# Row maxima by half batches, with new unit tables, in a cross-attention and ternary FFN block

## The chip, the cores and the metric

The program runs on all eight cores of one Trainium2 chip, with no exchange between them: each core takes two of the sixteen batches. The metric is device time in microseconds of the slowest core, as the median of several runs. One further execution of the kernel before was recorded by the hardware profiler; the rows below are from its slowest core, core 7.

## The reference

Cut to what matters (16 batches, 100 queries, 361 keys, model width 512, 16 query heads on 4 key-value groups, head width 32, hidden width 2048):

```python
q = layernorm(x) @ Wq                      # 16 heads
k, v = ctx @ Wk, ctx @ Wv                  # 4 groups
scores = q k^T / sqrt(32) + slope_h * (key - query);  masked by key
x = x + (softmax(scores) @ v) @ Wo
w = ternary_quant(w_gate_up), ternary_quant(w_proj)   # groups of 64: q = clip(round(w/mean|w|), -1, 1) * mean|w|
gate, up = layernorm(x) @ w_gate_up^T
h = silu(gate) * up
x = x + rms_norm(h) @ w_proj^T
```

## The kernel before

**Two streams of work share the engines.** One is the chain of the block: layernorm, query, key and value products, attention, output product, layernorm, FFN. The other is the quantization of the FFN weights on the chip, in 24 units of 128 x 1024 weights. A unit goes through: a fetch from HBM issued by GpSimd (`fetch`, L256, two units each); absolute values on ScalarE ("size", L339); group sums on TensorE (L729); their copy to SBUF on ScalarE ("scale", L348); and up to six numbered steps on VectorE: guard (L490), above (L498), keep (L505), signed (L469), less (L477) and, for two units only, ready (L483). GpSimd then adds the finished correction to the weights in memory by an accumulating DMA (`add`, L267). Fetches and adds share GpSimd's DMA queue, in the order of issue. A ring of six buffers holds a unit's values, so "above" of unit u waits for the add of unit u-6.

**How far each engine has come with the units at each point of the chain is written out by hand** in tables: `DVE_AT` and `DVE_FFN` count VectorE's steps (six to a unit, 150 in all), `SIZE_AT`, `SCALE_AT`, `SIZE_FFN` and `SCALE_FFN` count units on ScalarE, the `PE_` tables count units on TensorE, and the `FETCH_` tables count fetches. Every engine runs its own list strictly in order, so a unit put ahead of an operation of the chain delays that operation when its own input is late.

**The attention of one batch.** `select_to` (TensorE, L798) and `selected` (ScalarE, L375, L377) put the query and key rows of each group into operands `qst` and `kst`. `rows` (L821) makes the scores of two heads, queries by keys, in a pair of PSUM banks; `maxima` (VectorE, L612) takes the negated maximum of each query, 8 of these per batch. `turn_maxima` (TensorE, L829) transposes a batch's 16 x 100 maxima, `split_maxima` (VectorE, L617 to L621) cuts them into a high and a low f16 part, and the SyncE queue writes each part as one row of `qst` (L241). Then `cols` (L843) makes the scores again, keys by queries, with the maximum already subtracted by the matmul; there are 12 of these per batch (3 key tiles, 4 groups), alternating between PSUM banks 4 and 5. `exp` (ScalarE, L382) takes the exponential of each. `attend` (L855), once for each key tile, multiplies by the values and by ones (the sums of the softmax): 4 groups each, in 32 columns of the array each. `sums_out` copies both results out on ScalarE, `turn_sums` and `reciprocals` invert the sums, `spread` and `attended` multiply them in, and `project` (output product, L736) follows.

In the kernel before, `cols` of batch 0 waits until all its eight maxima are taken and both rows have landed; the first five `rows` of batch 1 stand ahead of it (`LEAD`). On TensorE the whole of `attend` for batch 1 stands behind the last `cols`.

## Time and profile before

| | us |
|---|---|
| median of 3 runs | 153.2 (151.88 to 153.24) |
| profiled execution, device time | 150.88 |
| its span on core 7, first to last instruction | 149.2 |
| spans of the eight cores | 145.5 to 149.2 |

The device time has 1.7 us around the span of the slowest core. Engines: PE is TensorE's matmuls, PEld its weight loads, DVE is VectorE, ACT is ScalarE, POOL is GpSimd, SP is SyncE; a q behind a name is that engine's DMA queue. A time in a row is in us from the span's start. PEclk is the granted clock of TensorE as a share of 2.4 GHz, so 0.50 is 1.2 GHz.

### The profile page before, as it was taken

To read this page: it belongs to the slowest core of one execution; us is meant where nothing else is said; L and a number is where in the kernel's file an instruction comes from. 1 tells how busy PE (TensorE), PEld (TensorE's weight loads), DVE (VectorE), ACT (ScalarE), POOL (GpSimd) and SP (SyncE) were. 2 spreads that over 40 slices of the span, in tenths; PEclk is the share of its full clock that TensorE was granted. 3 is DMA by queue.
4 is the path that set the end of the run, shared out by engine and by line. 5 is a ranking of instruction groups with operands and counts; after the bars stand their busy time and mean duration, and the time that the engine had idled before them with its cause. 6 is when DMAs were issued, how large, how long until landed. Compare 5 with 4: busy or idle time off the path is not lost.

```text
span 149.2 us, 2170 instructions; the slowest of 8 cores (145.5 to 149.2 us)
## 1 busy us (share of the span) xinstructions
PE 114.6 (77%) x772; PEld 72.3 (48%) x772; DVE 108.8 (73%) x209; ACT 85.2 (57%) x139; POOL 40.5 (27%) x61
## 2 busy tenths in 40 slices
PE   0038985999676654679886999965999999799980
PEld 0017973688343321322122343424899778578740
DVE  0617718379999995589800975988999999999640
ACT  3057037594769972487668827239879964733200
POOL 6480052009610200013200220063204287252020
PEclk9999997799999999755899599999999999999997
DMA  3999999999999999904600340034406449986003
GB/s 91 207 297 238 193 266 212 205 274 175 182 207 193 160 145 200 167 16 77 124 10 0 69 76 0 0 68 73 75 0 116 70 80 197 186 138 111 8 0 110
DMA packets 8887, 18.71 MB, mean 125 GB/s; under 512 B 972, under 2 KB 1810, under 8 KB 8620
## 3 DMA queue, kind: packets, MB, share of 16 engines
q0 software_dynamic: 7168, 13.03, 51.8%
q1 hardware_dynamic: 1708, 5.55, 12.3%
q8 instruction: 6, 0.10, 0.2%
q14 instruction: 5, 0.04, 0.1%
HBM read 17.14 MB, written 0.41 MB: 118 GB/s over the span
## 4 chain that ended last, share of the span: by engine, by line
PE 43%; DVE 24%; DMA 15%; ACT 9%; issue 4%; POOL 2%; SPq 1%; ACTq 0%; POOLq 0%
PE ps L736 17%; DMA w_ffn<-in_w_all 9%; PE ps L855 8%; PE ps L975 6%; DVE mx L612 5%; DVE qd L505 4%; PE ps L843 4%; DMA qst<-mrow 4%; DVE qd L477 3%; PE ps L729 3%; DVE qd L498 3%; DVE qd L469 3%; ACT big L382 3%; DMA xs<-in_x 2%; ACT qs L348 2%
## 5 line engine op out<-in xcount | busy, mean ns | idle before, releaser
L267 POOL DMA_DIRECT2D w_ffn<-qd x22 | 20.5, 1001 | 58.5 <-DVE qd L477 54.2
L348 ACT ACTIVATE qs<-ps 128x1024 bf16<-128x1024 f32 x24 | 24.5, 1020 | 14.0 <-PE ps L729 13.9
L729 PE MATMUL ps<-qa,block 128*128 128x512 bf16 x48 | 15.4, 404 | 17.1 <-ACT qa L333 10.0
L339 ACT ACTIVATE qa<-w_ffn 128x1024 bf16<-128x1024 bf16 x23 | 23.4, 1056 | 7.1 <-DMA w_ffn<-in_w_all 7.1
L736 PE MATMUL ps<-ctx_s,w_ffn 128*128 128x200 f16 x256 | 23.3, 249 | 1.1 <-DVE ctx_s L641 0.9
L736 PEld LDWEIGHTS ps<-ctx_s,w_ffn 128*128 128x128 bf16 x256 | 22.0, 98 | 3.1 <-issue 1.8
L382 ACT ACTIVATE big<-ps 128x400 f32<-128x400 f32 (+1 forms) x24 | 11.0, 502 | 9.9 <-PE ps L843 9.7
L498 DVE TENSOR_TENSOR qd<-qa,qs 128x1024 bf16<-128x1024 bf16 x24 | 16.3, 680 | 0.1
L505 DVE TENSOR_TENSOR qd<-qd,qs 128x1024 bf16<-128x1024 bf16 x24 | 16.3, 679 | 0.1
L477 DVE TENSOR_TENSOR qd<-qd,w_ffn 128x1024 bf16<-128x1024 bf16 x24 | 16.3, 678 | 0.1
L469 DVE SCALAR_TENSOR_TENSOR qd<-w_ffn,qd 128x512 uint32<-128x512 uint32 x24 | 16.3, 679 | 0.0
L612 DVE TENSOR_REDUCE mx<-ps 100x2 f32<-100x722 f32 x16 | 13.8, 900 | 3.4 <-PE ps L821 3.2
L975 PE MATMUL ps<-w_ffn,big 128*100 128x512 bf16 x64 | 14.8, 379 | 0.0
L729 PEld LDWEIGHTS ps<-qa,block 128*128 128x128 bf16 x48 | 3.8, 98 | 22.2 <-issue 11.8
L843 PE MATMUL ps<-qst,kst 103*128 103x400 f16 (+1 forms) x24 | 9.1, 431 | 4.3 <-DMA qst<-mrow 2.5
L490 DVE TENSOR_SCALAR qs<-qs 128x1024 bf16<-128x1024 bf16 x24 | 10.1, 419 | 2.0 <-ACT qs L348 2.0
L256 POOL DMA_DIRECT2D w_ffn<-in_w_all x11 | 8.2, 807 | 8.4 <-DMA ctx_s<-in_ctxT 8.4
L975 PEld LDWEIGHTS ps<-w_ffn,big 128*100 128x100 bf16 x64 | 7.8, 125 | 5.3
L821 PE MATMUL ps<-kst,qst 101*100 101x361 f16 x32 | 7.8, 331 | 2.7 <-DVE mx L612 1.9
L306 POOL DMA_DIRECT2D ctx_s<-ctx_s x6 | 5.3, 881 | 15.2 <-ACT ctx_s L443 10.2
L433 ACT ACTIVATE ctx_s<-ps 128x200 f32<-128x200 f32 x16 | 5.3, 335 | 6.0 <-PE ps L736 6.0
L736 PE MATMUL ps<-z1T,wq_s 128*128 128x200 f32 x32 | 8.0, 419 | 0.7 <-ACT z1T L357 0.7
(84 smaller groups left out, 156.1 us busy)
## 6 DMA issues: line engine op xcount, KB each, us to landing
w_ffn<-in_w_all POOLq DMA_DIRECT2D x11, 512.0 KB, 18.3
w_ffn<-qd POOLq DMA_DIRECT2D x22, 256.0 KB, 4.1
ctx_s<-in_ctxT SPq DMA_DIRECT2D x2, 722.0 KB, 16.6
ctx_s<-ctx_s POOLq DMA_DIRECT2D x6, 200.0 KB, 3.3
wq_s<-in_wq SPq DMA_DIRECT2D x1, 1024.0 KB, 10.3
wo_s<-in_wo SPq DMA_DIRECT2D x1, 1024.0 KB, 10.2
big<-in_w_all SPq DMA_DIRECT2D x1, 512.0 KB, 7.2
xs<-in_x SPq DMA_DIRECT2D x2, 200.0 KB
```

Of the source, the lines that this page charges most:

```text
L267: pool.dma_start(w_ffn[:, u, :], qd[:, u % RING, :], accum_op=ALU.add).then_inc(w_acc[u % RING], 16)
L339: A(qa[:, u % RING, :], w_ffn[:, u, :], ACT.Abs, scale=2.0).then_inc(abs_done, 1)
L348: A(qs[:, u % RING, :], ps_scale, ACT.Copy).then_inc(scale_done, 1)
L382: A(probs[0:KEYS[t], b, t, g, :], ps[0:KEYS[t], 4 + i % 2, 0:QW], ACT.Exp).then_inc(exp_done, 1)
L469: V.scalar_tensor_tensor(out=d, in0=w_ffn[:, u, :].bitcast(U32), scalar=SIGNS, in1=d, op0=ALU.bitwise_and, op1=ALU.bitwise_or).then_inc(si ...
L477: V.tensor_tensor(d, d, w_ffn[:, u, :], ALU.subtract).then_inc(less_done, 1)
L498: V.tensor_tensor(qd[:, u % RING, :], qa[:, u % RING, :], qs[:, u % RING, :], ALU.is_gt).then_inc(above_done, 1)
L505: V.tensor_tensor(qd[:, u % RING, :], qd[:, u % RING, :], qs[:, u % RING, :], ALU.mult).then_inc(kept_done, 1)
L612: V.tensor_reduce(mx[0:SQ, b, 2 * n:2 * n + 2], ps[0:SQ, bank:bank + 2, 0:SK], AX.X, ALU.max, negate=True).then_inc(max_done, 1)
L729: last = nc.tensor.matmul(ps[:, e, :], block64[:, :], qa[:, u % RING, e * 512:(e + 1) * 512], start=True, stop=True)
L736: last = nc.tensor.matmul(dst, left, right, start=(i == 0), stop=(i == len(pairs) - 1))
L975: last = nc.tensor.matmul(ps[0:SQ, 6 + b, :], h[:, 2 * j + mm, b * SQ:(b + 1) * SQ], w_ffn[:, proj_unit(j), mm * D:(mm + 1) * D], start=(j ...
```

## The change

Each batch's maxima are handled in two halves of eight heads (groups 0 and 1, then 2 and 3). There are four `turn_maxima`, four `split_maxima` and eight row DMAs (half as long each) instead of two, two and four. The turned maxima go to bank 2 instead of bank 6, and `rows` of batch 0 stay in banks 2 and 4, those of batch 1 in banks 2 and 6. The order of `cols`, `exp` and `attend` is now half by half: for each half three key tiles of two groups. `attend` takes two groups; its sums go to the array's other two column groups, so that the four products of a call still use four different ones. `LEAD` is 2, and `rows` come ahead of `cols` in the loop. Three half products of batch 1 stand between its `cols`, and `sums_out(0)` stands behind exponential 17 instead of behind the last. The residual of batch 0 comes ahead of `attended(1)`. The first fetch is issued after the first layernorm, and four fetches wait for the value weights instead of three for the first context. All tables are new.

```diff
-ROW_BANKS = [2, 4, 2, 4, 2, 4, 2, 4] + [2, 4, 2, 6, 2, 6, 2, 6]
-LEAD = 5
+ROW_BANKS = [2, 4, 2, 4, 2, 4, 2, 4] + [2, 6, 2, 6, 2, 6, 2, 6]
+LEAD = 2
+SUMS_OUT = 17
...
-DVE_AT = {"z1": 0, "mask": 6, "rowk": 12, "q": 13, "k0": 25, "k1": 32, "r0": 34, "r1": 37, "r2": 43, "r3": 43, "r4":
-          44, "m0": 44, "r5": 42, "r6": 42, "r7": 44, "m1": 63, "rs0": 71, "o0": 78, "rs1": 81, "o1": 82, "x0": 86,
-          "x1": 86, "z": 87, "zl": 97}
-DVE_FFN = [84, 99, 93, 105, 105, 111, 111, 117, 120, 124, 126, 137, 139, 145, 145, 150]
-SIZE_AT = {"z0": 1, "z1": 4, "q": 5, "k0": 8, "v0": 8, "k1": 8, "v1": 8, "s2": 8, "s3": 9, "s4": 11, "s5": 11, "s6":
-           12, "s7": 12, "cols": 13, "e3": 13, "e7": 13, "e11": 13, "e15": 14, "e19": 14, "pv0": 17, "pv1": 19, "zh":
-           20}
-SCALE_AT = {"z0": 1, "z1": 3, "q": 4, "k0": 4, "v0": 5, "k1": 6, "v1": 6, "s2": 8, "s3": 8, "s4": 8, "s5": 8, "s6": 8,
-            "s7": 8, "cols": 10, "e3": 11, "e7": 11, "e11": 12, "e15": 12, "e19": 12, "pv0": 13, "pv1": 17, "zh": 18}
-SIZE_FFN = [19, 21, 21, 21, 21, 22, 22, 24, 24, 24, 24, 24, 24, 24, 24, 24]
-SCALE_FFN = [14, 15, 15, 18, 19, 20, 20, 20, 21, 22, 22, 22, 24, 24, 24, 24]
-PE_AT = {"z0": 1, "z1": 1, "qa": 2, "q": 3, "k0": 4, "v0": 5, "k1": 5, "v1": 6, "cols": 7, "sums0": 12, "a0": 13,
-         "a1": 13, "s0": 13, "a2": 14, "sums1": 14, "w0": 14, "s1": 15, "w1": 17, "zt": 18}
-PE_ROWS = [4, 7, 8, 8, 8, 8, 8, 9, 9, 9, 10, 10, 11]
-PE_COLS = [0, 5, 5, 6, 10, 12, 12, 12, 12, 12, 12, 12]
-PE_PV = [6, 10, 13]
-PE_FFN = [14, 18, 18, 18, 19, 20, 20, 21, 21, 22, 22, 23, 24, 24, 24, 24]
-FETCH_AT = {"start": 0, "z": 4, "c0": 7, "c1": 5}
-FETCH_WITH = [5, 6, 12, 12, 12, 12, 12, 12, 12, 12, 12, 12, 12, 12, 12, 12, 12, 12, 12, 12, 12, 12]
-RSTD_WITH = (11, 12)
-SQUARES_WITH = [2, 14, 15, 15, 18, 21, 23]
+DVE_AT = {"z1": 0, "mask": 2, "rowk": 5, "q": 13, "k0": 19, "k1": 28, "r0": 28, "r1": 35, "r2": 38, "r3": 38, "r4":
+          40, "m0": 40, "r5": 40, "r6": 40, "r7": 40, "m1": 58, "rs0": 68, "o0": 77, "rs1": 77, "o1": 77, "x0": 86,
+          "x1": 86, "z": 86, "zl": 93}
+DVE_FFN = [92, 95, 97, 105, 108, 112, 114, 121, 122, 130, 132, 140, 140, 146, 149, 150]
+SIZE_AT = {"z0": 1, "z1": 2, "q": 4, "k0": 4, "v0": 4, "k1": 6, "v1": 6, "s2": 6, "s3": 7, "s4": 7, "s5": 7, "s6": 11,
+           "s7": 12, "cols": 12, "e3": 12, "e7": 12, "e11": 13, "e15": 13, "e19": 13, "pv0": 13, "pv1": 18, "zh": 18}
+SCALE_AT = {"z0": 0, "z1": 2, "q": 2, "k0": 3, "v0": 3, "k1": 5, "v1": 5, "s2": 5, "s3": 6, "s4": 6, "s5": 6, "s6": 7,
+            "s7": 9, "cols": 9, "e3": 11, "e7": 11, "e11": 12, "e15": 13, "e19": 13, "pv0": 13, "pv1": 17, "zh": 17}
+SIZE_FFN = [20, 21, 21, 22, 22, 23, 24, 24, 24, 24, 24, 24, 24, 24, 24, 24]
+SCALE_FFN = [17, 17, 17, 18, 19, 20, 20, 21, 22, 22, 23, 24, 24, 24, 24, 24]
+PE_AT = {"z0": 0, "z1": 1, "qa": 1, "q": 1, "k0": 2, "v0": 2, "k1": 4, "v1": 5, "cols": 7, "sums0": 10, "a0": 11,
+         "a1": 11, "s0": 11, "a2": 11, "sums1": 13, "w0": 14, "s1": 15, "w1": 17, "zt": 17}
+PE_ROWS = [6, 6, 6, 6, 6, 7, 8, 8, 8, 8]
+PE_COLS = [9, 9, 9, 10, 11, 12, 12, 12, 12, 12, 11, 11]
+PE_PV = [4, 13, 13]
+PE_FFN = [16, 18, 18, 18, 18, 19, 20, 21, 22, 22, 23, 24, 24, 24, 24, 24]
+FETCH_AT = {"start": 0, "z": 2, "wq": 2, "wk": 2, "c0": 0, "wv": 6, "c1": 7}
+FETCH_WITH = [8, 12, 12, 12, 12, 12, 12, 12, 12, 12, 12, 12, 12, 12, 12, 12, 12, 12, 12, 12, 12, 12]
+RSTD_WITH = (13, 13)
+SQUARES_WITH = [4, 14, 14, 16, 19, 21, 22]
...
-            for b in range(B):
-
+            for i in range(2 * B):
+
+                b, part = i // 2, i % 2
                 for half, done in ((0, mh_done), (1, ml_done)):
-                    sp.wait_ge(done, b + 1)
-                    sp.dma_start(qst[ROW_MAX + half:ROW_MAX + half + 1, b, :, :], mrow[:, b, half, :]
-                                 ).then_inc(m_rd[b], 16)
+                    sp.wait_ge(done, i + 1)
+                    sp.dma_start(qst[ROW_MAX + half:ROW_MAX + half + 1, b, 2 * part:2 * part + 2, :],
+                                 mrow[:, b, part, half, :]).then_inc(m_rd[i], 16)
...
-            for b in range(B):
-                pool.wait_ge(ctx_ld[b], 16)
-                fetch_to(FETCH_AT[f"c{b}"])
+            for name, landed in (("wq", wq_ld), ("wk", wk_ld), ("c0", ctx_ld[0]), ("wv", wv_ld), ("c1", ctx_ld[1])):
+                pool.wait_ge(landed, 16)
+                fetch_to(FETCH_AT[name])
...
-            def exp(b, t, g):
-                i = (b * KT + t) * G + g
+            def exp(i):
+                b, part, t = i // (KT * G), i // (KT * 2) % 2, i // 2 % KT
+                g = 2 * part + i % 2
                 act.wait_ge(col_ps, i + 1)
                 A(probs[0:KEYS[t], b, t, g, :], ps[0:KEYS[t], 4 + i % 2, 0:QW], ACT.Exp).then_inc(exp_done, 1)
 
             def sums_out(b):
-                act.wait_ge(pv_done, (b + 1) * KT)
+                act.wait_ge(pv_done, (b + 1) * 2 * KT)
...
+            maxima(0, 0, 2)
+            quant_to(DVE_AT["r0"])
+            maxima(0, 2, 4)
+            quant_to(DVE_AT["r1"])
+            maxima(0, 4, 6)
+            split_maxima(0, 0)
+            quant_to(DVE_AT["r2"])
+            maxima(0, 6, 8)
+            quant_to(DVE_AT["r3"])
+            maxima(1, 0, 2)
+            split_maxima(0, 1)
             quant_to(DVE_AT["r4"])
+            maxima(1, 2, 4)
             quant_to(DVE_AT["m0"])
+            maxima(1, 4, 6)
             quant_to(DVE_AT["r5"])
+            split_maxima(1, 0)
             quant_to(DVE_AT["r6"])
+            maxima(1, 6, 7)
             quant_to(DVE_AT["r7"])
             maxima(1, 7, 8)
+            split_maxima(1, 1)
...
+                if bank == 6:
+                    pe.wait_ge(sel_out, 2 * B * G)
+                if i in (6, 10, 14):
+                    pe.wait_ge(mc_done, (i - 2) // 4)
...
+            def turn_maxima(b, part):
+                i = 2 * b + part
+                pe.wait_ge(max_done, min(4 * i + 5, NH))
+                nc.tensor.transpose(ps[0:NH // 2, 2, 0:SQ],
+                                    mx[0:SQ, b, part * NH // 2:(part + 1) * NH // 2], ident[0:SQ, 0:SQ]
...
-            def attend(b, t):
-
-                pe.wait_ge(exp_done, (b * KT + t + 1) * G)
+            def attend(b, part, t):
+
+                pe.wait_ge(exp_done, ((2 * b + part) * KT + t + 1) * 2)
                 if t == 0:
                     pe.wait_ge(max_done, NH)
-                    pe.wait_ge(mc_done, B)
+                    if b:
+                        pe.wait_ge(mc_done, 2 * B)
                 n = KEYS[t]
-                for bank, left in ((6 - 4 * b, None), (7 - 4 * b, onesf[0:n, 0:DH])):
-                    for g in range(G):
-                        last = nc.tensor.matmul(ps[g * DH:(g + 1) * DH, bank, 0:QW],
+                for bank, left, side in ((6 - 4 * b, None, 0), (7 - 4 * b, onesf[0:n, 0:DH], 2)):
+                    for g in (2 * part, 2 * part + 1):
+                        at_g = (g ^ side) * DH
+                        last = nc.tensor.matmul(ps[at_g:at_g + DH, bank, 0:QW],
...
-                if n % 2:
-                    i = n // 2 + 2
-                    select_to(i // G, i % G)
+                if n == 5:
+                    turn_maxima(0, 0)
+                if n < 2 * G - 2:
+                    select_to((n + 2) // G, (n + 2) % G)
                 quant_to(PE_ROWS[n])
             for n in range(LEAD):
-                if n < 2:
-                    select_to(1, n + 2)
-                if n == 2:
-                    turn_maxima(0)
                 rows(1, n)
+                if n == 1:
+                    turn_maxima(0, 1)
                 quant_to(PE_ROWS[HALF + n])
             quant_to(PE_AT["cols"])
             for i in range(KT * G):
-                cols(0, i)
                 if i < HALF - LEAD:
                     rows(1, LEAD + i)
-                elif i == HALF - LEAD:
-                    turn_maxima(1)
+                if LEAD + i == 5:
+                    turn_maxima(1, 0)
+                if i == HALF - LEAD:
+                    turn_maxima(1, 1)
+                cols(i)
                 quant_to(PE_COLS[i])
             for t in range(KT):
-                attend(0, t)
+                attend(0, 0, t)
+                attend(0, 1, t)
                 quant_to(PE_PV[t])
-                for g in range(G):
-                    cols(1, t * G + g)
-            turn_sums(0)
-            quant_to(PE_AT["sums0"])
-            attend(1, 0)
-            quant_to(PE_AT["a0"])
-            attend(1, 1)
-            quant_to(PE_AT["a1"])
+                for i in range(2):
+                    cols(KT * G + 2 * t + i)
+            for t in range(KT):
+                for i in range(2):
+                    cols(KT * (G + 2) + 2 * t + i)
+                attend(1, 0, t)
+                quant_to(PE_AT[f"a{t}"])
+                if t == 0:
+                    turn_sums(0)
+                    quant_to(PE_AT["sums0"])
             spread(0)
             quant_to(PE_AT["s0"])
-            attend(1, 2)
-            quant_to(PE_AT["a2"])
+            for t in range(KT):
+                attend(1, 1, t)
```

`fetch(0)` is the fetch of unit 1, which was issued first of all on GpSimd before. VectorE's list after the last half is `reciprocals(0)`, `attended(0)`, `reciprocals(1)`, `residual(0)` with its statistics, `attended(1)`, `residual(1)`, with quantization between them by the tables.

## Rows read from the trace of the kernel before

**Rows 1.** The page's engine line: busy us (share) xinstructions of each engine.

```profile
PE 114.6 (77%) x772; PEld 72.3 (48%) x772; DVE 108.8 (73%) x209; ACT 85.2 (57%) x139; POOL 40.5 (27%) x61
```

**Rows 2.** Busy time by stretches: stretch, length, each engine, PEclk, DMA share, GB/s.

```profile
50.00:54.00 4.00, 2.59 (x14) 1.49 (x15) 3.94 (x7) 3.39 (x7) 0.85 (x1) 1.00 1.07 152
...
58.00:61.00 3.00, 0.55 (x4) 0.47 (x5) 0.23 (x1) 0.17 (x1) 0.00 (x0) 1.00 1.14 205
...
66.00:72.00 6.00, 5.54 (x23) 1.38 (x22) 6.00 (x12) 3.61 (x7) 1.69 (x2) 0.50 0.48 87
...
76.00:82.00 6.00, 4.52 (x32) 1.70 (x36) 0.11 (x1) 4.21 (x10) 0.00 (x0) 1.00 0.00 0
...
129.00:136.00 7.00, 7.00 (x68) 6.03 (x67) 7.00 (x15) 3.00 (x6) 3.09 (x4) 1.00 0.82 145
```

**Rows 3.** The chain that ended last, in order of time: start, us, what.

```profile
7.24 13.78 DMA w_ffn<-in_w_all
...
24.93 3.88 PE ps L736 x8
...
37.89 1.02 ACT qs L348
...
49.95 0.60 DVE qd L505
50.55 0.34 DVE qs L490
...
54.28 0.21 DVE mrow L619
...
55.15 5.25 DMA qst<-mrow
...
68.97 2.83 PE ps L855 x16
...
73.57 1.48 PE ps L855 x16
...
94.62 3.69 PE ps L736 x8
...
145.01 0.75 DVE xs L711
```

**Rows 4.** The timeline, merged: start, us, engine, line, operation, idle before it.

```profile
39.23 0.51 ACT L375 ACTIVATE qst<-ps 96x400 f16<-96x400 f32 x1
...
41.02 1.73 DVE L612 TENSOR_REDUCE mx<-ps 100x2 f32<-100x722 f32 x2 [0.30 <-PE ps L821]
...
60.83 1.47 ACT L382 ACTIVATE big<-ps 128x400 f32<-128x400 f32 x3 [3.61 <-PE ps L843]
...
73.50 0.88 PE L855 MATMUL ps<-big,v_s 128*32 128x400 f32 x8
...
74.20 0.85 PE L855 MATMUL ps<-big,onesf 128*32 128x400 f32 x8
...
74.99 0.51 PE L843 MATMUL ps<-qst,kst 103*128 103x400 f16 x2
...
78.89 1.86 ACT L382 ACTIVATE big<-ps 105x400 f32<-105x400 f32 x4 [1.69 <-PE ps L843]
...
88.47 0.50 ACT L386 ACTIVATE z1T<-ps 128x400 f32<-128x400 f32 x1 [3.18 <-PE ps L855]
...
103.59 4.28 PE L736 MATMUL ps<-ctx_s,w_ffn 128*128 128x200 f16 x48 [0.86 <-DVE ctx_s L641]
```

**Rows 5.** Who waited for whom: us in total, times, longest.

```profile
DVE rsum L626 <- PE ps L864: 8.0, 1, 8.0
ACT qa L339 <- DMA w_ffn<-in_w_all: 7.1, 1, 7.1
```

**Rows 6.** DMAs, us from issue to landing: the add of unit 0; rows of maxima.

```profile
DMA to landing us min/median/max: 18.2/18.2/18.2
...
DMA to landing us min/median/max: 2.1/3.9/5.2
```

More of the change, by code:

```diff
@@ L200, in xattn_ffn @@
         hh_done, hl_done, proj_ps, y_done = many("hh_done hl_done proj_ps y_done")
-        x_ld, ctx_ld, krow_ld, qaux_ld, m_rd, y_st = (
-            [sem(f"{n}{b}") for b in range(B)] for n in "x_ld ctx_ld krow_ld qaux_ld m_rd y_st".split())
+        x_ld, ctx_ld, krow_ld, qaux_ld, y_st = (
+            [sem(f"{n}{b}") for b in range(B)] for n in "x_ld ctx_ld krow_ld qaux_ld y_st".split())
+        m_rd = [sem(f"m_rd{i}") for i in range(2 * B)]
         wq_ld, wk_ld, wv_ld, wo_ld = many("wq_ld wk_ld wv_ld wo_ld")
@@ L417, in _ @@
             for i in range(B * KT * G):
-                exp(i // (KT * G), i // G % KT, i % G)
+                exp(i)
                 if i % G == G - 1 and i < B * KT * G - 1:
                     units(f"e{i}")
-            sums_out(0)
-            units("pv0")
+                if i == SUMS_OUT:
+                    sums_out(0)
+                    units("pv0")
             sums_out(1)
@@ L644, in z_low @@
                                        op0=ALU.mult, op1=ALU.subtract).then_inc(zl_done, 1)
-            for n in range(4):
-                maxima(0, 2 * n, 2 * n + 2)
-                quant_to(DVE_AT[f"r{n}"])
-            maxima(1, 0, 1)
+            maxima(0, 0, 2)
[9 more added lines that the diff above has]
+            split_maxima(0, 1)
             quant_to(DVE_AT["r4"])
-            split_maxima(0)
+            maxima(1, 2, 4)
             quant_to(DVE_AT["m0"])
-            maxima(1, 1, 3)
+            maxima(1, 4, 6)
             quant_to(DVE_AT["r5"])
-            maxima(1, 3, 5)
+            split_maxima(1, 0)
             quant_to(DVE_AT["r6"])
-            maxima(1, 5, 7)
+            maxima(1, 6, 7)
             quant_to(DVE_AT["r7"])
             maxima(1, 7, 8)
-            split_maxima(1)
+            split_maxima(1, 1)
             quant_to(DVE_AT["m1"])
@@ L667, in _ @@
             quant_to(DVE_AT["rs1"])
+            residual(0)
+            statistics(B)
+            aggregate(B)
+            quant_to(DVE_AT["o1"])
             attended(1)
-            quant_to(DVE_AT["o1"])
-            for b in range(B):
-                residual(b)
-                statistics(B + b)
-                aggregate(B + b)
-                quant_to(DVE_AT[f"x{b}"])
+            quant_to(DVE_AT["x0"])
+            residual(1)
+            statistics(B + 1)
+            aggregate(B + 1)
+            quant_to(DVE_AT["x1"])
             for b in range(B):
```

45 lines of the change are left out of this document (22 added, 23 removed).

## The prediction, made before the changed kernel had run

> **What bounds the kernel now.** I read the page's engine line first: of the span of 149.2 us TensorE is busy 114.6 and VectorE 108.8 [rows 1], so neither fills the span, and the question is where each is idle. The table by stretches answers it [rows 2]. From 129 to 136 both are busy all the time, and the first FFN product starts at 103.59 [rows 4]: from there the FFN is a full pipeline of 41.4 us, to the last output at 145.01 [rows 3]. Ahead of it are two holes on VectorE: 0.23 us of work in 58 to 61 and 0.11 in 76 to 82. The waits name the second: 8.0 us for the transposed softmax sums [rows 5]. The chain, read in order of time, says what stands behind both [rows 3]. The rows of maxima of batch 0 are ready at 54.28 and land at 55.15 + 5.25 = 60.40; only then can the exponentials start (60.83, after ScalarE had been idle 3.6 us [rows 4]). The last exponential of batch 1 ends at 78.89 + 1.86 = 80.75, then all products of batch 1 with the values follow, and its sums leave PSUM only at 88.47 [rows 4]. So the middle is a latency chain (maxima, DMA, exponentials, products) with VectorE's quantization waiting beside it. In the start ScalarE waits 7.1 us for raw weights of units 2 and 3 [rows 3, 5] with chain work queued behind, and the key product after that wait takes 3.88 us for 8 matmuls [rows 3].
>
> **The change, in the order of time.** I lay the new order along the instruction lists, each step at the end of its last input, with durations of the rows: a VectorE step 0.60 (guard 0.34) [rows 3], a maximum 1.73/2 = 0.87, an exponential 1.86/4 = 0.46 [rows 4], a scale on ScalarE 0.95 from start to start (1.02 recorded [rows 3]), a size about as much.
>
> *Start.* Units 2 and 3 leave the query stage: their sums now stand behind the second key product, so TensorE goes from the query product straight to the first key product. The fetch of unit 1 leaves the time of the query weights' load. I place the query product at about 11 to 19, keys and values behind each other to 32, and the first selection copy at 35.0 against 39.23 [rows 4]. VectorE, with 28 steps done instead of 32, reaches its first maximum at 38.3 against 41.02 [rows 4]. The bound is what the raw loads do: no gain at all if units 2 to 5 land 3 us later than now, 2.7 us if they don't.
>
> *First half of batch 0.* From 38.3: six maxima 5.2, the steps of 28 to 34 3.4, turn and copy 0.5. The high part is ready at 47.4 against 54.28 [rows 3]. With the same 5.25 us in the loaded queue (lowest 2.1, highest 5.2 [rows 6]) both parts are there at 53.3. A faster landing gives nothing: `cols` 0 stands behind `rows` of batch 1, pair 2, which needs the second split, and that I place at 53.4. So `cols` 0 at 53.7 against 60.4, and, with one scale ahead of it on ScalarE, the first exponential at 55.5 against 60.83.
>
> *VectorE to its last split.* 16 maxima 13.8, four splits of three small operations (0.2 each [rows 3], 0.72 together) 2.9, the steps of 28 to 40 5.5, a wait of 1.1 for scale 6 (four sizes stand ahead of it on ScalarE), and 1.3 of turns: 24.6, so 62.9. The two extra splits cost 1.4 and lie on this path; the hole at 58 to 61 pays for them. The added wait in this list is "above" of unit 6 at 53.9. It needs the add of unit 0, which the new order puts behind fetch 7 in GpSimd's queue instead of behind fetch 6. In the kernel before it lands 18.2 us after issue, at 43.5 [rows 6]; one fetch more of 1.05 MB, at 205 GB/s of the loaded queue [rows 2], is 5.1, which puts it at 48.6. It is covered by 5 us. Behind it on VectorE would be all maxima of batch 1 from pair 2 on, and TensorE and ScalarE wait for those.
>
> *Exponentials.* Those of batch 0 run at the pace of the maxima until 61.6, with scales 9 and 10 (1.9) between them, and end at 65.4. Those of batch 1 take 5.6 for twelve, 3 of sizes and scales, 1.0 for the copies of batch 0's sums, 1.1 of handshake: 76.1 against 80.75.
>
> *Behind them* only three half products are left (half of 1.48 each [rows 3]) and the spread of batch 0 (0.7): 78.9 against 88.47. This is the largest term: half of batch 1's products moved under the exponentials. Then turn 1.2, output product of batch 0 3.5, one unit's sums and the second spread 1.3. Here a new wait costs 1.3: unit 14's sums stand ahead of the second output product on TensorE and need scale 13, which ScalarE does behind five sizes (80.0 to 85.0). Second output product at 86.4 against 94.62 [rows 3], FFN at 95.2 against 103.6: **minus 8.4**.
>
> *Given back.* TensorE has 17 units summed instead of 18 by then, one of 0.43 more in the full stretch: plus 0.4. VectorE has 86 steps done instead of 87; its 64 steps at 2.75/6 and 8.3 for the hidden products make 37.6, under TensorE's 41.8, so it hides with 4.2 to spare. TensorE's clock: after the idle 58 to 60.4 the granted clock is 0.50 in 66 to 72 [rows 2], and the first product with the values takes 2.83 there against 1.48 later [rows 3]. The new order has a gap of 2.6 us too, at 43.4 to 46.0, where TensorE waits in the turn for the fifth maximum. I take one product at the low clock, plus 1.35; none is the lower bound, all of them the rival below. Sum: -8.4 + 0.4 + 1.4 = **-6.6 us**. On the profiled execution that is 150.88 - 6.6 = 144.3. That execution lies 2.3 under the median, so the forecast is 153.2 - 6.6 = **146.6**.
>
> **Rivals.** (1) TensorE stays at 1.2 GHz from its gap at 43.4 to 77. Three whole products cost 1.35 more each and three half ones 0.7, together 6 with the first already counted: 151.2. For it: the low clock of now holds through 66 to 72, with TensorE 5.54 of 6 us busy [rows 2]. Against it: in 50 to 54 the mix of `rows` and selections keeps it busy 2.59 of 4 us, and the clock is granted in full [rows 2].
> (2) The start doesn't move because raw weights land later, and VectorE enters the FFN ten steps behind, which uses up its 4.2 to spare: minus 6.6 plus 2.7 plus about 0.6: 149.9. Against it: the total loaded is the same.
> (3) More changes between full-width and 32-column products: six blocks of `attend` instead of three between `cols`. If the array has to run empty at each change, one costs at most about a pair of `cols`, 0.51 [rows 4]; six more changes are 3.1 us: 149.7. Against it: the trace shows no gap at such a change, as the sums' products from 74.20 on last 0.85 and the next `cols` begin at 74.99 [rows 4]. The Trainium skill, "TensorEngine Tiling (Array Packing)", section "Tiling Modes", says that changing the tiling mode drains TensorE; the rows bear no such price out, so I give this little chance.
> (4) Slower: the add of unit 0 lands late. If GpSimd's queue serves it only with the last raw loads (the DMA share is still 1.14 in 58 to 61 and 0.48 in 66 to 72 [rows 2], so about 62), the wait on VectorE at 53.9 grows to about 8 with the maxima queued behind it: 146.6 + 8 = 154.6. It decides from 53.9 on, microsecond for microsecond, and makes the kernel slower from about 60.5. Against it: now the add lands at 43.5, long before the end of the raw loads.
> (5) Slower too: half products don't share the array across two PSUM banks. Then each key tile costs 1.48 more, six times 8.9: 155.5. Against it: the products of the two banks overlap now, 73.50 + 0.88 against a start at 74.20 [rows 4].
> That the change doesn't do what it says I exclude: the waits on the four landings are separate.
>
> **How the numbers follow.** Forecast (144.6 to 148.8) 0.58; rival 1 0.13, rival 2 0.12, rival 3 0.04, rival 4 0.06, rival 5 0.07. The range takes in the forecast with no loss of clock and a gain of another 1.5 in handshakes (143.8), and rivals 1 to 3 up to 152.0; left out are the two slower ones and the ends. A measurement of this kernel tells 1% (1.5 us) from no change. Faster by over 1%: the forecast, rivals 2 and 3, half of rival 1: 0.78 after a little for the ends. Within 1%: the rest of rival 1 and parts of 2 and 3: 0.10. Slower: 0.12.
>
> **What would show it.** First maximum near 38, first `cols` near 54, last exponential near 76, second output product near 86, first FFN product near 95, and an FFN of 41 to 42 us. VectorE's holes at 58 and 76 gone, one of some 2 us at 71. A long wait of "above" for an add before 60 is rival 4; products with the values of more than 1.5 us a key tile at PEclk 1.00 are rival 5, at 0.50 rival 1. I am wrong if the exponentials of batch 1 end near 80 after all, or if the FFN grows by what the attention saves.

## The result, and the profile after

| | before | after |
|---|---|---|
| median, us (4 runs each, same chip) | 152.78 (151.88 to 153.24) | 147.19 (146.54 to 148.64) |
| ratio, 95% interval | | 0.9654 [0.9562, 0.9746] |
| profiled execution, device time, us | 150.88 | 147.62 |
| its slowest span, us | 149.2 (core 7) | 145.9 (core 6) |

The kernel is faster by 3.5%; timed again beside the experiments it had the ratio 0.9653 [0.961, 0.9696]. The forecast was 146.6. In some groups of runs the cores of one half of the chip had a lower granted clock throughout an execution; the ratios leave those out, and where too few others remained no ratio is given and only the undisturbed cores are read.

The head of the page after, beside [rows 1]: busy times have hardly moved, the span is shorter by 3.3 us. The last line is the granted clock in tenths, in 40 slices of 3.65 us.

```profile
span 145.9 us, 2187 instructions; the slowest of 8 cores (142.3 to 145.9 us)
...
PE 115.3 (79%) x774; PEld 74.5 (51%) x774; DVE 110.5 (76%) x215; ACT 84.7 (58%) x139; POOL 40.2 (28%) x61
...
PEclk9999999888899985699999999955999999999999
```

Two dents stand in the clock line, the first at 54 to 60, the second at about 95 to 102. The first was there before, at 62 to 72 (of this [rows 2] shows 66 to 72); the second is new on this core.

The timeline of after, core 6 (start, us, engine, line, operation, idle before it), at the steps that the prediction placed, beside [rows 4]:

```profile
49.93 0.43 DVE L496 TENSOR_SCALAR qs<-qs 128x1024 bf16<-128x1024 bf16 x1 [1.87 <-ACT qs L352]
...
54.83 0.67 DVE L504 TENSOR_TENSOR qd<-qa,qs 128x1024 bf16<-128x1024 bf16 x1
...
55.14 0.54 PE L865 MATMUL ps<-qst,kst 103*128 103x400 f16 x1
...
64.83 0.25 DVE L628 TENSOR_TENSOR mrow<-mc,mrow 8x100 f16<-8x100 f32 x1
...
75.58 0.26 DVE L634 RECIPROCAL rsum<-ps 100x16 f32<-100x16 f32 x1 [2.27 <-PE ps L888]
...
77.03 0.90 ACT L387 ACTIVATE big<-ps 105x400 f32<-105x400 f32 x2 [0.38 <-PE ps L865]
...
80.76 0.51 ACT L391 ACTIVATE z1T<-ps 128x400 f32<-128x400 f32 x1 [2.83 <-PE ps L879]
```

| step, us | predicted | measured |
|---|---|---|
| first selection copy | 35.0 | 35.38 |
| first maximum | 38.3 | 38.58 |
| first `cols` | 53.7 | 55.14 |
| first exponential | 55.5 | 57.48 |
| last split ends | 62.9 | 65.08 |
| last exponential ends | 76.1 | 77.93 |
| sums of batch 1 leave PSUM | 78.9 | 80.76 |
| second output product | 86.4 | 88.04 |
| first FFN product | 95.2 | 97.12 |
| FFN, first product to last on TensorE | 41.8 | 44.60 |

The new order is all there. The waits of after (who waited for whom: us in total, times, longest) answer to [rows 5]:

```profile
DVE qs L496 <- ACT qs L352: 9.8, 4, 5.3
...
DVE rsum L634 <- PE ps L888: 2.3, 1, 2.3
...
ACT qa L343 <- DMA w_ffn<-in_w_all: 5.7, 1, 5.7
```

VectorE's 8.0 us before the reciprocals are 2.3, and ScalarE's 7.1 for raw weights 5.7; VectorE's longest waits are now for scales. The chain of after, in order of time, has three whole key tiles of values at 1.48 each (the first is shown), as at full clock in [rows 3], and later the FFN:

```profile
66.75 1.48 PE ps L879 x16
...
88.04 3.45 PE ps L754 x8
...
97.12 5.12 PE ps L754 x32
```

**Where the time came from.** From span start to the first FFN product: 103.59 to 97.12, minus 6.47. From there to TensorE's last FFN product: 41.38 to 44.60, plus 3.22. Together minus 3.25; the two profiled executions differ by 3.26. These are the slowest cores of two executions; by the medians over the eight cores of each, the first FFN product comes 5.9 earlier (101.65 to 95.73) and the FFN is 2.7 longer. The 5.12 us in the chain is the first 32 FFN products. The same 32 took 2.91 on core 4 of the same execution, and the stretches (length, TensorE busy, granted clock, DMA share, GB/s) of core 6 and then core 4 show why:

```profile
58.00:60.00 2.00, 2.00 (x8) 0.50 1.12 201
...
93.00:95.00 2.00, 1.19 (x7) 0.97 0.00 0
95.00:97.00 2.00, 0.83 (x4) 0.50 0.00 0
...
99.00:101.00 2.00, 2.00 (x14) 0.50 0.60 105
```

```profile
95.00:97.00 2.00, 1.17 (x14) 1.00 0.03 8
97.00:99.00 2.00, 1.95 (x22) 1.00 0.19 35
```

On core 6 the grant falls to 0.50 (1.2 GHz) at about 95, while TensorE waits for the layernorm ahead of the FFN, and the FFN begins in it. On core 4 it stays at 1.00 (2.4 GHz), and its FFN takes 42.39 from first to last product. The excess on core 6, 44.60 - 42.39 = 2.21, is the difference of the first 32 products, 5.12 - 2.91 = 2.21. On the six other cores the grant falls behind the same wait, but only about 1 us after the FFN's first product; there these 32 take 4.50 to 4.57 and the FFN 44.04 to 44.05. Before, the FFN followed a like wait and took 41.37 or 41.38 on five of eight cores; on cores 1, 4 and 5 the grant stood at 0.50 in 100 to 102, and it took 41.62 to 43.07. The fall came on three cores there and comes on seven now.

### The profile page after: what moved, and what is told of

It reads as the page before. It is cut to its first block, busy times and chain, and to the rows that moved or that the text cites. A ratio compares the mean times of both kernels' runs of the same rounds, so it can differ in the third digit from the quotient of the medians.

```text
span 145.9 us, 2187 instructions; the slowest of 8 cores (142.3 to 145.9 us)
## 1 busy us (share of the span) xinstructions
PE 115.3 (79%) x774; PEld 74.5 (51%) x774; DVE 110.5 (76%) x215; ACT 84.7 (58%) x139; POOL 40.2 (28%) x61
## 3 DMA queue, kind: packets, MB, share of 16 engines
q1 hardware_dynamic: 1708, 5.55, 12.6%
## 4 chain that ended last, share of the span: by engine, by line
PE 57%; ACT 16%; DVE 13%; DMA 6%; issue 4%; SPq 1%; POOL 1%; ACTq 0%; DVEq 0%
PE ps L754 29%; PE ps L1003 8%; ACT qa L343 6%; DMA wq_s<-in_wq 6%; PE ps L747 6%; ACT qs L352 5%; PE ps L879 4%; PE ps L865 3%; PE ps L841 3%; PE ps L816 2%; DVE mx L618 2%; DVE qd L475 2%; DVE qd L504 2%; DVE qd L511 2%; DVE qd L483 1%
## 5 line engine op out<-in xcount | busy, mean ns | idle before, releaser
L754 PE MATMUL ps<-ctx_s,w_ffn 128*128 128x200 f16 x256 | 25.3, 262 | 1.3 <-DVE ctx_s L649 1.3
L754 PEld LDWEIGHTS ps<-ctx_s,w_ffn 128*128 128x128 bf16 x256 | 23.7, 103 | 3.5 <-issue 1.6
L747 PE MATMUL ps<-qa,block 128*128 128x512 bf16 x48 | 16.1, 419 | 8.0 <-ACT qs L352 8.0
L747 PEld LDWEIGHTS ps<-qa,block 128*128 128x128 bf16 x48 | 4.3, 104 | 14.7 <-issue 13.7
L841 PE MATMUL ps<-kst,qst 101*100 101x361 f16 x32 | 9.2, 382 | 1.8 <-DVE mx L618 1.0
L760 PE MATMUL ps<-ident,zrow 100*128 100x100 f32 x16 | 3.3, 355 | 7.8 <-DVE zrow L542 7.7
L439 ACT ACTIVATE ctx_s<-ps 128x200 f32<-128x200 f32 x16 | 5.1, 335 | 7.4 <-PE ps L754 7.4
L879 PE MATMUL ps<-big,v_s 128*32 128x400 f32 (+1 forms) x48 | 9.4, 505 | 0.0
## 6 DMA issues: line engine op xcount, KB each, us to landing
ctx_s<-in_ctxT SPq DMA_DIRECT2D x2, 722.0 KB, 13.5
```

The source lines that it names most:

```text
L747: last = nc.tensor.matmul(ps[:, e, :], block64[:, :], qa[:, u % RING, e * 512:(e + 1) * 512], start=True, stop=True)
L754: last = nc.tensor.matmul(dst, left, right, start=(i == 0), stop=(i == len(pairs) - 1))
L879: last = nc.tensor.matmul(ps[at_g:at_g + DH, bank, 0:QW], v_s[0:n, b, t, g * DH:(g + 1) * DH] if left is None else left, probs[0:n, b, t, ...
```

## The experiments

The base is the changed kernel, run unchanged beside the second and the third group. It did not run beside the first group (`e1_fill`, `e2_same_columns`, `e3_both_halves`, `e4_products_last`), whose ratios are set against the result's 0.9654.

> The changed kernel once more, unchanged, beside the others, as their base on this chip: both theories expect a ratio to the kernel before of 0.955 to 0.975.

Measured: 146.04, ratio 0.9653 [0.961, 0.9696]. Seven cores have an FFN of 43.73 to 44.06, core 6 one of 42.39.

> The changed kernel unchanged, as base for the three fillers on the same chip: ratio 0.96 to 0.97 to the kernel before, FFN 43.7 to 44.6 us on every core whose granted clock falls before it and 42.4 on a core where it does not.

Measured: no ratio; on cores 4 to 7 the FFN takes 43.66 to 44.05.

**Filler products ahead of the FFN.** 33 products that nobody reads, of 128 x 200, go into bank 3 where TensorE waits between the second output product and the FFN:

```diff
+            quant_to(PE_AT["w1"] - 1)
+            fill(12)
             quant_to(PE_AT["w1"])
-            for b in range(B):
-                turn(B + b, 7 - b)
+            turn(B, 7)
+            fill(7)
+            turn(B + 1, 6)
+            fill(14)
```

> Adds 33 products of 128x200 that nobody reads, in the gaps of TensorE between the second output product and the first FFN product (12, 7 and 14 of them). My theory: the FFN gave back 2 to 3 us because TensorE idled there, and the granted clock was 0.50 over the first FFN products (the first pair took 4.5 to 5.1 us on seven cores, 2.9 on the one whose clock stayed at 1.00). With the gaps filled the clock stays at 1.00, the first pair takes 2.9, and the kernel is 1.5 to 2 us faster than the changed one: 145.2 to 145.7. Rival a: the clock falls whatever TensorE does there: no difference, 147.2, or 0.5 slower by the products themselves. Rival b: the pair is faster but the FFN waits for VectorE's or ScalarE's units instead and ends at the same time: the first pair 2.9, the time 147.2.

> The filler kernel of the first group once more, now beside the changed kernel. Theory A (the filler products keep TensorE's granted clock up ahead of the FFN and that is worth the 1.65 us of the FFN's length, 44.05 to 42.39): 1.65 us under the changed kernel, a ratio of 0.953 to 0.956. Rival B (the first filler run had a better chip; what the clock gives in the FFN is lost elsewhere): within 0.7 us of the changed kernel.

Measured, first time: 144.03, ratio 0.9545 [0.9477, 0.9613]; again on another chip: 144.63, ratio 0.9504 [0.9452, 0.9556], an interval that lies under that of the changed kernel. So the filler version beats both kernels. The timeline of the first, core 3, and its stretches on core 0:

```profile
93.95 1.37 PE L909 MATMUL ps<-select,block 128*128 128x200 f16 x14
95.40 2.91 PE L754 MATMUL ps<-ctx_s,w_ffn 128*128 128x200 f16 x32
...
105.87 0.59 PE L747 MATMUL ps<-qa,block 128*128 128x512 bf16 x2 [1.21 <-ACT qs L352]
...
111.89 0.59 PE L747 MATMUL ps<-qa,block 128*128 128x512 bf16 x2 [0.52 <-ACT qs L352]
```

```profile
93.00:95.00 2.00, 1.91 (x24) 1.00 0.03 8
95.00:97.00 2.00, 2.00 (x23) 1.00 0.61 109
```

The clock stays at 1.00, the 32 products take 2.91, and the FFN 42.38 or 42.39 on all sixteen cores of the two profiles. The second new cost is in the first fence too: two waits for scales inside the FFN (scale 18 ahead of the sums of unit 19, scale 20 ahead of those of unit 21), 1.21 + 0.52 = 1.73. That accounts for what is left over 41.38: the kernel before had waits of 0.27 and 0.88 in its FFN, so 0.58 more, and one unit's sums more at 0.43: 1.01, and 42.39 - 41.38 is 1.01.

**Only the last 14 of the filler products**, just ahead of the FFN; the other 19 are left out:

```diff
-            fill(12)
...
-            fill(7)
             turn(B + 1, 6)
             fill(14)
```

> Of the three groups of filler products only the last, 14 products just ahead of the first FFN product. Theory A (the clock falls in answer to the idle stretches after the second output product, ahead of these 14): the clock has fallen by then, the first 32 products of the FFN take 4 to 5.2 us as without filler, FFN 43.7 to 44.3 us, no faster than the changed kernel. Rival B (only what TensorE does in the last microseconds ahead of the FFN counts): first 32 products 2.91, FFN 42.4, as fast as the full filler.

Measured: no ratio; its fastest execution took 146.36, and the fastest of the changed kernel beside it 145.8. On cores 4 to 6 of the profile the first 32 products take 2.91 and the FFN 42.38. On core 7 the clock falls before the filler starts. Its timeline:

```profile
94.47 0.77 PE L760 MATMUL ps<-ident,zrow 100*128 100x100 f32 x4 [0.70 <-DVE zrow L542]
95.03 2.54 PE L909 MATMUL ps<-select,block 128*128 128x200 f16 x14
```

Here the 14 products themselves run at 1.2 GHz (2.54 against 1.37), and the FFN takes 42.76. So neither theory holds for all cores: the 14 were enough on three of four, and where the fall came first, some of its cost remained. The time of this version stays open.

**Sums back in the column groups of the value products.** The sums of a group go to the group's own 32 columns, as before the change:

```diff
-                for bank, left, side in ((6 - 4 * b, None, 0), (7 - 4 * b, onesf[0:n, 0:DH], 2)):
+                for bank, left, side in ((6 - 4 * b, None, 0), (7 - 4 * b, onesf[0:n, 0:DH], 0)):
...
-                                                rsum[0:SQ, b, a * G + (g ^ 2):a * G + (g ^ 2) + 1].to_broadcast([SQ, DH]),
+                                                rsum[0:SQ, b, a * G + g:a * G + g + 1].to_broadcast([SQ, DH]),
```

> Undoes one part of the change: the sums of a half go to the same two column groups of the array as the products with the values, not to the other two. My theory: products in different column groups overlap even when they write different PSUM banks, and the other two groups are what keeps a key tile at 1.48 us; without them a half takes 1.4 to 1.5 instead of 0.74, twelve halves 8.9 us more on TensorE, of which about 4.5 to 6 lie on the path (the three whole tiles of batch 0 behind each other, and the three last halves), so 151.5 to 153. Rival: the overlap comes from the order in which products are issued and not from the columns: no difference, 147.2.

Measured: 150.75, ratio 0.9956 [0.9908, 1.0004]. Against the changed kernel that is a loss of 4.6 us: the difference of the ratios, 0.9956 - 0.9654, times the 151.97 of the kernel before beside it. With the intervals of the two ratios put together (root of the sum of squares) it lies between 3.0 and 6.2; the next two are reckoned likewise. The timeline of core 0, a whole key tile of batch 0 and then half a tile of batch 1:

```profile
65.69 0.89 PE L879 MATMUL ps<-big,v_s 128*32 128x400 f32 x8
66.39 0.87 PE L879 MATMUL ps<-big,onesf 128*32 128x400 f32 x8
67.19 0.51 PE L865 MATMUL ps<-qst,kst 103*128 103x400 f16 x2
...
73.14 0.87 PE L879 MATMUL ps<-big,v_s 128*32 128x400 f32 x4
73.83 0.84 PE L879 MATMUL ps<-big,onesf 128*32 128x400 f32 x4
74.61 0.64 PE L888 MATMUL ps<-ident,z1T 128*100 128x128 f32 x4
```

A whole tile still takes 1.50 from start to start (65.69 to 67.19), since the two halves stand behind each other and fill four groups. A half tile alone takes 1.47 (73.14 to 74.61) instead of 0.81 (74.08 to 74.89 in the profile after): its values and sums no longer overlap. Six such halves at 0.66 more are 4.0 us, and the traces have it where it should be: from the last split to the last exponential 14.2 us against 12.85 in the profile after, and from there to the sums 5.34 against 2.83, 3.9 together on every core. In the Trainium skill, "TensorEngine Tiling (Array Packing)", the section "Tiling Modes" has it that different tiles can work in parallel; 0.81 against 1.47 agrees. Its rule that a change of mode drains TensorE, which rival 3 weighed, has no price to be seen here either. The recorded ends of matmuls are modelled, so the starts decide: in the profile after, core 6, the key tile that starts at 66.75 is followed by the next at 68.67, 1.92 later: the 1.48 of a tile and 0.44 for the two full-width `cols` between them, in which both changes are included.

**Half batches taken away from the landing.** The first `cols` of a batch waits for the rows of both halves:

```diff
-                if k % (2 * KT) == 0:
-                    pe.wait_ge(m_rd[2 * b + part], 32)
+                if k % (KT * G) == 0:
+                    pe.wait_ge(m_rd[2 * b], 32)
+                    pe.wait_ge(m_rd[2 * b + 1], 32)
```

> Undoes the half batch at one place: the first columns product of each batch waits until the maxima of both halves have landed; all else stays. My theory by the trace of the changed kernel: the second half's maxima are split at 54.9 and land some 5.5 us later, so the first columns product of batch 0 moves from 55.1 to about 60.5; the score rows of batch 1 queued behind it on TensorE move by as much, and with them the last split, 65.1 to about 68; the exponentials of batch 0 then run without pauses and win back a part. Some 2 to 3 us slower: 149.2 to 150.2. Rival a: the early landing is not on the path, because the exponentials keep pace with VectorE's maxima anyway: within 0.7 us of 147.2. Rival b: all of it is on the path: 5.4 slower, 152.6.

Measured: 153.11, ratio 1.0139 [1.0024, 1.0255]: slower than the kernel before by 1.4%, and 7.4 us above the changed one (5.1 to 9.6 by the intervals). Chain of core 5, and the idle row of its timeline:

```profile
54.03 0.81 PE ps L841 x2
54.85 5.13 issue
59.98 0.49 PE ps L866
...
71.08 2.82 PE ps L880 x16
```

```profile
61.97 2.79 DVE L618 TENSOR_REDUCE mx<-ps 100x2 f32<-100x722 f32 x3 [5.53 <-PE ps L841]
```

The second half's landing, some 5 us, stands bare in the chain; there it is named "issue", since the chain shows no releaser for it. VectorE waits 5.53, as the maxima of batch 1 stand behind `cols` on TensorE. The delay is carried to the end: the first `cols` starts 21.6 us after the first maximum on core 5, against 16.6 on core 6 of the profile after, and from there to the last split both take 9.2 to 9.9. So all of it is on the path, as rival b has it; the 2 to 3 us of my theory, by which the exponentials win back a part, did not hold. Two pieces come on top. The first value product, which TensorE enters at 1.2 GHz on cores 4, 5 and 7, takes 2.82 against 1.48, 1.3 more; and the FFN's first 32 products take 5.33 to 5.49 on five cores, against 4.50 to 4.57 on most cores of the profile after, some 0.9 more. With the landing's 5.1 that is 7.3.

**Products of batch 1 behind the last `cols`.** The first half's products with the values, which the change put between the `cols`:

```diff
             for t in range(KT):
                 for i in range(2):
                     cols(KT * (G + 2) + 2 * t + i)
-                attend(1, 0, t)
-                quant_to(PE_AT[f"a{t}"])
...
+            for t in range(KT):
+                attend(1, 0, t)
+                quant_to(PE_AT[f"a{t}"])
```

> Undoes one part: the three half products of batch 1 with the values that stand between its columns products are moved behind the last of them, as in the kernel before. The prediction called the early half its largest term. My theory: 3 x 0.74 = 2.2 us more behind the last exponential, less 0.5 as the exponentials get their columns earlier: 1.5 to 2.2 us slower, 148.7 to 149.4. Rival: the half was free either way, because VectorE's reciprocals and quantization set the time of the second output product: within 0.5 us of 147.2.

Measured: 148.2, ratio 0.9809 [0.9715, 0.9903], 2.4 us above the changed kernel by the ratios (0.4 to 4.4 by their intervals; the times themselves, 148.2 and 147.19, differ by 1.0). The chain of core 3, and a row of its timeline:

```profile
76.03 3.29 PE ps L879 x24
```

```profile
82.12 0.50 ACT L391 ACTIVATE z1T<-ps 128x400 f32<-128x400 f32 x1 [5.55 <-PE ps L879]
```

Here ScalarE waits 5.55 us from the last exponential to the sums, against 2.83 in the changed kernel: 2.7 more. But this is so on cores 1 and 3 alone, the slowest two, whose granted clock was low there (core 3: 0.50 in 76 to 78); three half products take 3.29 there. On the six other cores the wait is 4.40, 1.6 more; on core 0, at granted clock 1.00, the three take 2.15. On every core the last exponential comes 0.5 to 0.7 earlier, as its `cols` are no longer held up. So the hidden halves are worth some 0.9 us at the full clock and 2.2 where it falls. The rival, within 0.5 us, falls; my 1.5 to 2.2 is reached only where the clock was low.

**The old order of the raw loads**, with unit 1 fetched first of all:

```diff
-FETCH_AT = {"start": 0, "z": 2, "wq": 2, "wk": 2, "c0": 0, "wv": 6, "c1": 7}
-FETCH_WITH = [8, 12, 12, 12, 12, 12, 12, 12, 12, 12, 12, 12, 12, 12, 12, 12, 12, 12, 12, 12, 12, 12]
+FETCH_AT = {"start": 1, "z": 4, "wq": 0, "wk": 0, "c0": 7, "wv": 0, "c1": 0}
+FETCH_WITH = [5, 6, 12, 12, 12, 12, 12, 12, 12, 12, 12, 12, 12, 12, 12, 12, 12, 12, 12, 12, 12, 12]
...
+            fetch_to(FETCH_AT["start"])
             nc.gpsimd.memset(minus_half[:, :], -0.5).then_inc(set_done, 1)
             nc.gpsimd.memset(onesf[:, :], 1.0).then_inc(set_done, 1)
-            fetch_to(FETCH_AT["start"])
```

> The changed kernel with the old order of the raw loads: unit 1 is fetched first of all, beside the query weights, and fetches 3 to 6 go out at their old points. Theory A (the prediction's start term: taking unit 1's fetch out of the time of the query weights' load and starting the others earlier is what brings the first maximum from 41.0 to 38.6): slower than the changed kernel by 1.5 to 2.7 us, first maximum back at 40 or later. Rival B (the start is gained by units 2 and 3 leaving the query stage alone; the order of the loads only shares the same bytes differently): within 0.7 us of the changed kernel, first maximum at 38.3 to 39.0.

Measured: 148.82, ratio 0.9857 [0.9801, 0.9913], 2.8 us above the changed kernel beside it (146.04). First the timeline of this kernel, core 5, the query product and the first maxima; then the query product of after, core 5:

```profile
12.98 7.88 PE L754 MATMUL ps<-z1T,wq_s 128*128 128x200 f32 x32 [1.27 <-DMA wq_s<-in_wq]
...
40.58 3.43 DVE L618 TENSOR_REDUCE mx<-ps 100x2 f32<-100x722 f32 x4
```

```profile
11.83 7.49 PE L754 MATMUL ps<-z1T,wq_s 128*128 128x200 f32 x32 [1.63 <-DMA wq_s<-in_wq]
```

The query product waits for the query weights in both, and with the early fetch they land later. By the medians over the eight cores, this kernel against `after_again`, it starts at 12.40 against 10.71 and ends at 20.37 against 18.00, and what follows keeps these 2.4 us: the first maximum is at 39.49 against 37.07, `cols` 0 at 55.80 against 53.54. The chain of core 5 runs through the load of the context instead, but TensorE waits only 0.33 us for that, and on this core alone. So most of the 2.8 comes in the start, and by the reason that theory A gives. Theory A holds, though the loss is a little above its range and the median of the first maximum, 39.49, a little under its 40; rival B is out. Which of the fetches does it isn't separated: the edit moves unit 1's, and also two more that were issued ahead of the query weights' landing, behind the first layernorm.

**Scales ahead of sizes**, on top of the filler. In `SIZE_AT`, "s6" goes from 11 to 9 as well, and the first slot of the FFN's loop is turned round like the second. The other version has the table entries but not the turned slots, and `PE_FFN[4]` is 19 instead of 18:

```diff
-           "s7": 12, "cols": 12, "e3": 12, "e7": 12, "e11": 13, "e15": 13, "e19": 13, "pv0": 13, "pv1": 18, "zh": 18}
+           "s7": 12, "cols": 12, "e3": 12, "e7": 12, "e11": 13, "e15": 13, "e19": 13, "pv0": 13, "pv1": 17, "zh": 18}
...
-SCALE_FFN = [17, 17, 17, 18, 19, 20, 20, 21, 22, 22, 23, 24, 24, 24, 24, 24]
+SCALE_FFN = [17, 17, 18, 18, 19, 20, 20, 21, 22, 22, 23, 24, 24, 24, 24, 24]
...
-                size_to(SIZE_FFN[2 * j + 1])
                 quant_to(SCALE_FFN[2 * j + 1])
+                size_to(SIZE_FFN[2 * j + 1])
```

> On top of the filler kernel, ScalarE's scales go ahead of sizes where VectorE or TensorE waited for them: scale 6 behind two sizes instead of four in the selection stage, size 17 behind the turned copies, and in the FFN each scale ahead of the sizes of its slot. Theory A (these waits lie on the path: VectorE's 1.87 us for scale 6 stands ahead of all maxima of batch 1, TensorE's 1.2 us in the FFN for scale 17 stands ahead of products): first cols 1.5 to 1.9 us earlier than in the filler kernel, the FFN 0.5 to 1.2 shorter, 1.5 to 2.8 us faster than the filler kernel. Rival B (the sizes put back come due later and hold VectorE or the landing of the maxima instead): within 0.7 us of the filler kernel.

> The filler kernel with four table entries: scale 6 ahead of two of the four sizes, size 17 behind the turned copies, scale 17 and the sums of unit 18 one pair of products earlier in the FFN. Theory A (the waits for scales 6 and 17 to 18 lie on the path): attention 0.4 to 0.9 shorter, FFN 0.3 to 0.8 shorter than 42.39, in all 0.7 to 1.5 us under the filler kernel. Rival B (the same waits come back one unit later): FFN 42.4 or more, within 0.5 us of the filler kernel.

Measured: 146.1, ratio 0.9654 [0.961, 0.9697]; and 150.17 over all executions (145.39 to 157.11), ratio 0.9602 [0.9543, 0.9661]. Neither gains over the filler alone (0.9545, 0.9504), and both have an FFN of 43.42 to 43.44 on every core, 1.04 longer. The timeline of the second, core 1, the waits of TensorE and one of VectorE:

```profile
102.42 0.59 PE L747 MATMUL ps<-qa,block 128*128 128x512 bf16 x2 [0.73 <-ACT qs L352]
...
102.53 0.37 DVE L705 SCALAR_TENSOR_TENSOR big<-ps,ctx_s 128x200 f32<-128x200 f32 x1 [1.33 <-ACT ctx_s L439]
...
108.36 1.53 PE L754 MATMUL ps<-ctx_s,w_ffn 128*128 128x200 f16 x16 [0.80 <-DVE big L705]
...
113.14 0.59 PE L747 MATMUL ps<-qa,block 128*128 128x512 bf16 x2 [1.09 <-ACT qs L352]
```

The waits of the filler version (1.73 in two) come back as three, 2.62 together: the scale pulled forward stands ahead of a silu on ScalarE, VectorE waits 1.33 for that silu (L439) with its own list behind, and TensorE meets the delay at 108.36, now as a wait for VectorE. In the middle scale 6 does come earlier, and so do the score rows, but in the first kernel `cols` 0 then waits for the landing (0.68 on core 6), and starts at 55.12; that is its slowest core, and by the median over the cores `cols` 0 comes only 0.3 to 0.4 earlier than with the filler alone. Both theories A fell. The rivals B are right in kind (the waits come back), but by the ratios the loss is 0.9 to 2.3 us, more than they allowed.

**Filler in the score stage too**, 16 more unread products where TensorE waits for scale 6:

```diff
+                if n == 6:
+                    pe.wait_ge(max_done, 6)
+                    fill(16, 4)
                 quant_to(PE_ROWS[n])
```

> On top of the filler kernel, 16 more unread products of 128x200 between the seventh and the eighth pair of rows of batch 0, where TensorE waited 1.8 us for scale 6 at 48 to 50. Theory A (the idle time at 48 to 50 is what the low clock at 54 to 60 follows, and the low clock costs VectorE about 1 to 2 us before the last split): granted clock 1.00 in 54 to 60, pairs of rows 0.47 each instead of 0.81, 0.7 to 2 us faster than the filler kernel. Rival B (the sparse stretch from 50 to 54 alone brings the clock down, or VectorE's maxima set the pace there whatever the clock): within 0.5 us of the filler kernel, with the low clock still there in the first case and gone in the second.

Measured: 146.63, ratio 0.9625 [0.9577, 0.9674], no gain over the filler alone; by the ratios it is 1.2 to 1.8 us slower than that, so theory A falls, and rival B is right about the low clock and not about the time. The low stretch is moved, not removed. Stretches of core 1 and then core 3 of one execution:

```profile
54.00:56.00 2.00, 2.00 (x7) 0.50 1.05 129
...
64.00:66.00 2.00, 1.78 (x19) 1.00 0.11 21
```

```profile
54.00:56.00 2.00, 1.34 (x8) 1.00 1.04 173
...
58.00:60.00 2.00, 1.94 (x7) 0.50 1.14 204
...
66.00:68.00 2.00, 1.80 (x11) 0.50 0.01 2
68.00:70.00 2.00, 2.00 (x17) 0.57 0.28 50
```

Both cores start `cols` 0 within 0.02 us of each other (54.07 and 54.09). Core 1 is at 1.2 GHz from about 53.5 to 57 and starts its FFN at 94.99; core 3 from about 56 to 69.5, and starts it at 98.50. The same instructions differ by 3.5 us.

## Why the prediction came out as it did

**What bounds the kernel: shown.** The middle was a latency chain. Putting the landing of the second half back on it cost 7.4 us (5.1 to 9.6), three half products 0.9 at the full clock and 2.2 where it falls.

**Start: right in size on the slowest cores, and in its reason.** Predicted 35.0 and 38.3, measured 35.38 and 38.58, and the old order of the loads alone gives back 2.8 us. The reason given was the query weights' load, and the query product does wait for it and comes 1.7 later with the old order. Core 7 of before was the latest of its eight at the first maximum, though (38.28 to 41.02): by the medians over the cores the start gains 1.4, 39.48 to 38.08 (2.4 against the 37.07 of `after_again`), where the prediction had 2.7. Rival 2 is out.

**"A faster landing gives nothing": right.** The score rows of batch 1 that start at 54.53 last 0.81, `cols` 0 starts at 55.14 right behind them, and its row shows no wait for a DMA.

**VectorE's list from the first maximum to the last split: the step that failed first.** It is 24.6 us in the prediction and 26.5 measured (38.58 to 65.08; 25.5 to 26.5 over the cores). The wait for scale 6 is 1.87 for 1.1, and VectorE waits for score rows five times (0.36, 0.25, 0.18, 0.32 and 0.73 us, together 1.84), which the list had at nothing; the turns cost 0.67 instead of 1.3. That is 0.77 + 1.84 - 0.63, some 2.0. Only the 0.25 and the 0.18 fall where the granted clock is 0.50, in 54 to 60. The longest, at 62.73, is at 1.00: there the score rows stand on TensorE behind the sums of unit 10, which wait 0.57 for scale 9 on ScalarE. With the start 0.3 late, `cols` 0 comes 1.4 late, the first exponential 2.0, the last split 2.2; what follows carries these 2 us on and adds nothing (last exponential 1.8, FFN 1.9). So the term "minus 8.4" measures 6.5.

**The low clock: in the wrong place, and too small.** The prediction put 1.35 on the first value product, after a gap at 43.4 to 46.0. All value products ran at 2.4 GHz. The clock held through that gap on seven of the eight cores (on core 4 it stood at 0.50 in 46 to 48, and it fell there on five of eight cores of `after_again`). In 54 to 60, in the score rows, it is low on all, and it falls again at the FFN, where it costs 2.21 on the slowest core and 1.65 on most. Rival 1, 1.2 GHz up to 77, did not come about here; that it can in part is seen where the landing was put back (2.82) and on core 3 of the score filler.

**Given back in the FFN: mis-sized.** Predicted plus 0.4, measured plus 3.22. The unit's 0.43 is there. Missing were 0.58 of waits for scales (18 and 20), because the prediction asked only whether VectorE's work hides there and left out ScalarE's order, and the 2.21 of clock.

**Behind the last exponential: right in size, the reason incomplete.** From there to the sums the prediction has 2.8 us, and 2.83 were measured; the 7.7 of before it puts down to the products of batch 1. The chain of before, core 7, has two other things in it:

```profile
80.65 0.51 ACT z1T L386
...
81.20 0.65 PE ps L864 x4
81.85 4.52 PE ps L855 x32
```

The copy of batch 0's sums and their turn stand between the last exponential (80.75) and the products (81.85), 1.1 us; the change moved them to exponential 17. And the two whole key tiles behind it take 4.52 at a granted clock of 0.59 and 0.56 in 82 to 86, against 2.82 on core 1: 1.7 of low clock. On five cores of before the whole stretch is 6.01 or 6.02. The products themselves account for the other 2.1 on core 7, and what three hidden halves bring to the kernel's time is the 0.9 to 2.2 of the experiment. Moving the copy was not tried alone.

**The new wait for scale 13: right,** 0.80 where 1.3 stood. The wait of "above" for the add of unit 0: covered, as the row at 54.83 has no wait; rival 4 is out. Rival 5 is out by 1.48 per key tile. Rival 3 is out: a key tile and the two `cols` behind it take 1.92 from start to start, with both changes in it, where the rival had 0.51 for each change alone.

**The sum.** On the profiled pair the terms are -6.5 + 3.2 = -3.3, not -6.6. That the forecast came near the median all the same was to a good part luck: the prediction added 2.3 for the distance of the profiled execution before from its median (1.9 by the four runs), while the one after lies 0.4 above its own. By the medians the gain is 5.6, by the two profiles 3.3. In the 26 executions of the kernel before that stand in the ratios of the experiments, the median is 151.65, only 0.8 above the profiled one. What makes the median execution of before 1 to 2 us longer than its profiled one stays open, since there is one trace of it. A longer low clock would do it: in 25 of these 26 the slowest core's mean granted clock is below the 0.936 of core 7 in the profile (median 0.917). Where the clock is low there is not shown.

## What to carry to other kernels

When a latency chain is cut short, ask at which clock the engine that waits at its end does its next work: here 1.65 to 2.2 us of the gain went into the first FFN products at 1.2 GHz, and 33 products that nobody reads, put into the wait, brought that back. Split a reduction and its DMA in halves where the second half's 5 us can lie under other work, and pay for it in small operations on an engine with a hole. Here single edits of a tuned order gained nothing: a scale pulled forward by one slot came back as longer waits in the FFN.

## What was unexpected of the hardware

The granted clock differs between cores of one execution that come to a stage within 0.02 us of each other: in that stretch some 13.5 us at 1.2 GHz on core 3 and 3.5 on core 1 of the score filler, and 3.5 us between them at the FFN. Filler ahead of the low stretch in the score rows moved it or left it, and did not end it. Where the clock holds, the FFN repeats within 0.01 us on sixteen cores of two executions (42.38 or 42.39).
